# A mixture-of-experts visit with 16 slots of 512 rows and 6 slots of 256 rows instead of 22 slots of 512

### What is the reference?

```python
def reference(x, adj, gnn_weight, gnn_bias, Wr, br, ln_g, ln_b, W1, b1, W2, b2):
    # x (16, 512, 128), adj (16, 512, 512), 8 experts, hidden 512, float32
    g = adj @ (layernorm(x) @ gnn_weight) + gnn_bias
    x = x + g
    xt = layernorm(x).reshape(8192, 128)
    probs = softmax(xt @ Wr + br)
    top_p, top_idx = top_k(probs, 2)
    weights = top_p / top_p.sum(-1)
    xn = layernorm(xt)
    for e in range(8):                       # every expert, dense in the reference
        xe = xn * ln_g[e] + ln_b[e]
        y[e] = gelu_exact(xe @ W1[e] + b1[e]) @ W2[e] + b2[e]
    ffn = sum over the 2 chosen experts of weights * y[chosen]
    return x + ffn.reshape(16, 512, 128)
```

### What was edited?

Rows are counted in blocks of 256. Each expert's blocks are paired into full slots of 512 rows, and a block left over goes into a short slot of 256 rows (or a full slot left free); full slots beyond 16 are spread over two short ones. A visit still has 22 slots, now 16 full and 6 short. Short slots are every second slot of a stretch of 12: slots 4, 6, ..., 14 of the first visit, and slots 11, 13, ..., 21 of the second, so that all short slots of a visit have one parity and one of the two weight buffers. In a short slot every operation has 256 columns instead of 512, with two parts of 128 rows instead of four; the number of up and down matmuls is the same. The table takes more small DVE operations in more dependent steps, and what of it depends only on the slot number is computed in the graph stage (`plan_slots`). The diff, cut to its core:

```diff
     UT = 2 * Q
+    BLOCK = TILE // 2
+    BLOCKS = (TOK - (E - 1)) // BLOCK + E - 1
     VT = (TOK - (E - 1)) // TILE + E - 1
+    FULL = BLOCKS - VT
+    SHORT = VT - FULL
+
+    MIXED = (4, VT + 1 - 2 * SHORT)
+    assert (BLOCKS, VT, FULL, SHORT, MIXED) == (38, 22, 16, 6, (4, 11))
     TILES = K * VT
     REGION = TOK + TILE
...
 
+        def is_short(t):
+            k = t % VT - MIXED[t // VT]
+            return 0 <= k < 2 * SHORT and k % 2 == 0
+
+        def parts(t):
+
+            return J // 2 if is_short(t) else J
+
+        def size(t):
+            return parts(t) * P
+
+        def parts_before(t):
+            return sum(parts(i) for i in range(t))
+
         def tile_rows(t):
             w = WA if t < VT else WB
-            return xt[t % NS][:, 0:J * w].rearrange("p (j c) -> p j c", c=w)
+            return xt[t % NS][:, 0:parts(t) * w].rearrange("p (j c) -> p j c", c=w)
 
...
             return per * (t // slots + 1)
+
+        def sent_to(t):
+
+            return 16 * sum(parts(i) for i in range(t % NS, t + 1, NS))
...
                 sp.dma_start(tile_rows(t).rearrange("p j c -> p (j c)"),
-                             dram[bass.ds(row, TILE), :].rearrange("(p j) c -> p (j c)", j=J)).then_inc(xt_in[s], 16)
+                             dram[bass.ds(row, size(t)), :].rearrange("(p j) c -> p (j c)", j=parts(t))).then_inc(xt_in[s], 16)
                 sp.dma_start(bbuf[s][:, :], bpack[:, bass.ds(e, 1), :].rearrange("p o b -> p (o b)")).then_inc(bias_in[s], 16)
 
             for s in range(2):
...
                 if n >= NS:
-                    sp.wait_ge(sent[n % NS], nth(n - NS, NS, J * 16))
+                    sp.wait_ge(sent[n % NS], sent_to(n - NS))
...
                     act.wait_ge(h_done, HC * t + c + 1)
-                    act.activation(h[:, c, :], psH[c][:, :], ACT.Gelu, bias=bbuf[s][:, c:c + 1]).then_inc(gelu_done, 1)
+                    act.activation(h[:, c, 0:m], psH[c][:, 0:m], ACT.Gelu, bias=bbuf[s][:, c:c + 1]).then_inc(gelu_done, 1)
                     if 1 <= c <= 2:
                         act.wait_ge(gelu_done, HC * t + c)
-                        act.activation(h_hi[p][:, c - 1, :], h[:, c - 1, :], ACT.Copy).then_inc(hi_done, 1)
+                        act.activation(h_hi[p][:, c - 1, 0:m], h[:, c - 1, 0:m], ACT.Copy).then_inc(hi_done, 1)
 
             def copy_yT(t):
                 if t >= 1:
...
+                p, m = t % 2, size(t)
                 pe.wait_ge(w1_in[p], nth(t, 2, 16))
                 pe.wait_ge(x_split, 2 * t + 2)
                 for c in chunks:
                     if t >= 1:
                         pe.wait_ge(gelu_done, HC * (t - 1) + c + 1)
                     hi, lo = (w1buf[p][:, a, c * P:(c + 1) * P] for a in range(2))
-                    nc.tensor.matmul(psH[c][:, :], hi, x_hi[p][:, :], start=True, stop=False)
-                    nc.tensor.matmul(psH[c][:, :], hi, x_lo[p][:, :], start=False, stop=False)
-                    nc.tensor.matmul(psH[c][:, :], lo, x_hi[p][:, :], start=False, stop=True).then_inc(h_done, 1)
+                    nc.tensor.matmul(psH[c][:, 0:m], hi, x_hi[p][:, 0:m], start=True, stop=False)
+                    nc.tensor.matmul(psH[c][:, 0:m], hi, x_lo[p][:, 0:m], start=False, stop=False)
+                    nc.tensor.matmul(psH[c][:, 0:m], lo, x_hi[p][:, 0:m], start=False, stop=True).then_inc(h_done, 1)
 
             def down(t):
-                p = t % 2
+                p, m = t % 2, size(t)
...
-                    nc.tensor.matmul(psY[:, :], hi, h_hi[p][:, c, :], start=(c == 0), stop=False)
-                    nc.tensor.matmul(psY[:, :], hi, h_lo[p][:, c, :], start=False, stop=False)
-                    last = nc.tensor.matmul(psY[:, :], lo, h_hi[p][:, c, :], start=False, stop=(c == HC - 1))
+                    nc.tensor.matmul(psY[:, 0:m], hi, h_hi[p][:, c, 0:m], start=(c == 0), stop=False)
+                    nc.tensor.matmul(psY[:, 0:m], hi, h_lo[p][:, c, 0:m], start=False, stop=False)
+                    last = nc.tensor.matmul(psY[:, 0:m], lo, h_hi[p][:, c, 0:m], start=False, stop=(c == HC - 1))
                 last.then_inc(y_done, 1)
...
+            def plan_slots():
+
+
+                step(V.tensor_scalar(mixed_i[:, :, :, :], mixed_i[:, :, :, :], 1.0, float(2 * SHORT + 1), ALU.max, ALU.min))
+                after_steps()
+                step(V.tensor_scalar(shorts_i[:, :, :, :], mixed_i[:, :, :, :], 1, None, ALU.logical_shift_right))
+                after_steps()
+                step(V.tensor_copy(shorts[:, :, :, :], shorts_i[:, :, :, :]))
+                after_steps()
+                before_it = shorts[:, 0, :, :]
+                step(V.tensor_tensor(short[:, :, :], shorts[:, 1, :, :], before_it, ALU.subtract))
...
+                after_steps()
+                step(V.tensor_tensor(pair_0[:, :, :], pair_a[:, :, :], pair_b[:, :, :], ALU.add))
+                step(V.scalar_tensor_tensor(offset[:, :, :], second[:, :, :], float(BLOCK), short[:, :, :], ALU.mult, ALU.mult))
+                after_steps()
...
+                if u == 1:
+                    plan_slots()
...
-            entry(V.tensor_scalar(cnt_i[:, :, :], psCnt, float(TILE - 1), None, ALU.add))
+            entry(V.tensor_scalar(cnt_i[:, :, :], psCnt, float(BLOCK - 1), None, ALU.add))
             entry(V.tensor_tensor(pad_row[:, :, :], psCnt, region_of[:, :, :], ALU.add))
             settle()
...
+            entry(V.tensor_scalar(blocks_i[:, :, :], cnt_i[:, :, :], BLOCK.bit_length() - 1, None, ALU.logical_shift_right))
+            entry(V.tensor_scalar(pairs_i[:, :, :], cnt_i[:, :, :], TILE.bit_length() - 1, None, ALU.logical_shift_right))
+            settle()
+            entry(V.tensor_copy(units[:, :, 0, :], pairs_i[:, :, :]))
+            entry(V.scalar_tensor_tensor(units[:, :, 1, :], pairs_i[:, :, :], -2.0, blocks_i[:, :, :], ALU.mult, ALU.add))
...
+            pairs, odds = (t_end[:, :, n, E - 1] for n in range(2))
+            both = [P, 2, K]
+            entry(V.tensor_scalar(over[:, :], pairs, -float(FULL), 0.0, ALU.add, ALU.max))
+            entry(V.tensor_scalar(spare[:, :], odds, -float(SHORT), 0.0, ALU.add, ALU.max))
+            entry(V.tensor_tensor(t_start[:, :, :, :], t_end[:, :, :, :], units[:, :, :, :], ALU.subtract))
+            entry(V.tensor_scalar(free_1[:, :], t_end[:, 0, 0, E - 1:E], -1.0, float(FULL), ALU.mult, ALU.add))
+            settle()
...
+            entry(V.tensor_tensor(query[:, :, :, 1], odd_part[:, :, :], by_wide[:, :, :], ALU.add))
+
+            entry(V.tensor_scalar(need_of[:, :], need_1[:, :], float(MIXED[0] + SHORT - 1), float(SHORT + 1), ALU.max, ALU.add))
+            settle()
+            entry(V.tensor_tensor(query[:, :, :, 0], pair_0[:, :, :], by_used[:, :, :], ALU.add))
+            settle()
+            asked = query[:, :, :, :].rearrange("p c k l -> p c (k l)").unsqueeze(3).to_broadcast([P, 2, K * 2, E])
+
+            def lists(edge):
...
+            entry(V.tensor_tensor(tab[:, :, 2], eid[:, 0, :], eid[:, 1, :], ALU.not_equal))
+            entry(V.scalar_tensor_tensor(last_row[:, :], real[:, 0:1], float(TILE), tile_early[:, :], ALU.mult, ALU.subtract))
             entry(V.tensor_scalar(tab[:, 1, 3:4], need[:, :], 1.0, None, ALU.max))
-            entry(V.scalar_tensor_tensor(tab[:, 0, 3:4], row_1[:, 0:1], last_row[:, 0:1], tile_early[:, :], ALU.add, ALU.is_gt))
+            settle()
+            entry(V.tensor_tensor(tab[:, :, 0], row_12[:, :], row_3[:, :], ALU.add))
+            entry(V.tensor_scalar(tab[:, 0, 3:4], row_12[:, 0:1], last_row[:, 0:1], 0.0, ALU.add, ALU.is_gt))
...
             def split_h(t, c):
-                p = t % 2
+                p, m = t % 2, size(t)
                 if c == 0 and t >= 2:
                     dve.wait_ge(y_done, t - 1)
                 if c < 2:
                     dve.wait_ge(hi_done, 2 * t + c + 1)
                 else:
                     dve.wait_ge(gelu_done, HC * t + c + 1)
-                    V.tensor_copy(h_hi[p][:, c, :], h[:, c, :]).then_inc(h_split, 1)
+                    V.tensor_copy(h_hi[p][:, c, 0:m], h[:, c, 0:m]).then_inc(h_split, 1)
                     dve.wait_ge(h_split, 6 * t + (3, 5)[c - 2])
-                V.tensor_tensor(h_lo[p][:, c, :], h[:, c, :], h_hi[p][:, c, :].bitcast(FP32), ALU.subtract).then_inc(h_split, 1)
+                V.tensor_tensor(h_lo[p][:, c, 0:m], h[:, c, 0:m], h_hi[p][:, c, 0:m].bitcast(FP32), ALU.subtract).then_inc(h_split, 1)
...
-                for j in range(J):
+                for j in range(parts(t)):
                     V.scalar_tensor_tensor(sum_of(t, j), psYt[:, j * D:(j + 1) * D], tile_rows(t)[:, j, 0:1], sum_of(t, j),
                                            ALU.mult, ALU.add).then_inc(summed, 1)
```

More of the change, by code:

```diff
@@ L117, in build @@
         add_two = sb("add_two", [64, P], FP32R)
[L120 to L126, removed]
@@ new lines, in build @@
+        slot_i, turn_i, turn2_i = (sb(n, [P, 2, K], I32) for n in ("slot_i", "turn_i", "turn2_i"))
```

(76 more changed lines are left out.)

73 lines of the change are left out of this document (44 added, 29 removed).

### Where does the old version spend its time?

The page is one execution under the profiler, slowest core; times in us unless marked ns, Lnnn a source line. Parts: engine busy times, 40 slices in busy tenths (PEclk is TensorE's granted clock), DMA queues, the critical chain, the costliest instruction groups (busy, mean ns, idle before and its releaser), DMA issues. The chain is left out here.

```text
span 502.3 us, 8564 instructions
## 1 busy us (share of the span) xinstructions
PE 436.2 (87%) x2269; PEld 343.4 (68%) x2269; DVE 387.0 (77%) x1238; ACT 279.3 (56%) x505; POOL 260.4 (52%) x255
## 2 busy tenths in 40 slices
PE   3899999999994047999799999979999999999940
PEld 2566767767673036888688888857888888888830
DVE  6668788887779417899689999975899999999840
ACT  4666558647541034666646666635666666666610
POOL 1000434633645620476656777774377677777772
PEclk9999999999996558999999999997999999999995
DMA  8979689887942497269989799894977566775110
GB/s 251 302 223 320 221 278 341 268 285 255 348 158 72 169 379 274 81 170 258 345 235 300 230 288 309 285 338 133 312 252 265 178 232 212 235 236 166 36 52 2
DMA packets 61648, 116.73 MB, mean 232 GB/s; under 512 B 14372, under 2 KB 31482, under 8 KB 61600
## 3 DMA queue, kind: packets, MB, share of 16 engines
q1 hardware_dynamic: 50336, 90.73, 57.1%
q0 software_dynamic: 10112, 21.21, 12.1%
q10 hardware_dynamic: 1152, 4.26, 2.2%
HBM read 94.75 MB, written 43.85 MB: 276 GB/s over the span
## 5 line engine op out<-in xcount | busy, mean ns | idle before, releaser
L1026 DVE TENSOR_TENSOR h_lo<-h,h_hi 128x512 fp32r<-128x512 f32 x176 | 123.1, 701 | 28.8 <-ACT h_hi L517 25.8
L1093 POOL DMA_INDIRECT rows_b<-xt x88 | 96.5, 1096 | 69.0 <-DVE xt L1031 48.7
L514 ACT ACTIVATE h<-bank,bbuf 128x512 f32<-128x512 f32 x176 | 119.5, 687 | 17.2 <-PE bank L673 16.5
L1097 POOL DMA_INDIRECT out_dram<-xt x88 | 97.8, 1111 | 50.1 <-DVE xt L1031 28.7
L1080 POOL DMA_INDIRECT rows_a<-rows,slot x64 | 64.4, 1006 | 113.2 <-DVE rows L906 89.3
L523 ACT ACTIVATE yT<-bank,bbuf 128x512 f32<-128x512 f32 x44 | 30.3, 690 | 99.8 <-PE bank L685 99.8
L671 PE MATMUL bank<-x_hi,w1buf 128*128 128x512 f32 x176 | 71.8, 408 | 11.7 <-DMA w1buf<-w_dram 9.1
L683 PE MATMUL bank<-h_hi,w2buf 128*128 128x512 f32 x176 | 73.1, 415 | 0.0
L672 PE MATMUL bank<-x_lo,w1buf 128*128 128x512 f32 x176 | 70.9, 403 | 0.0
L673 PE MATMUL bank<-x_hi,w1buf 128*128 128x512 f32 x176 | 70.7, 402 | 0.0
L685 PE MATMUL bank<-h_hi,w2buf 128*128 128x512 f32 x176 | 69.2, 393 | 0.0
(11 more groups left out here) (165 smaller groups left out, 663.4 us busy)
## 6 DMA issues: line engine op xcount, KB each, us to landing
w1buf<-w_dram SPq DMA_DIRECT2D x44, 512.0 KB
w2buf<-w_dram SPq DMA_DIRECT2D x44, 512.0 KB
adj_sb<-in_adj_dram SPq DMA_DIRECT2D x16, 1024.0 KB, 6.5
xt<-rows_a SPq DMA_DIRECT2D x22, 520.0 KB, 6.0
xt<-rows_b SPq DMA_DIRECT2D x22, 516.0 KB, 4.4
rows_b<-pad_tile SPq DMA_DIRECT2D x9, 516.0 KB, 7.9
rows_a<-pad_tile ACTq DMA_DIRECT2D x8, 520.0 KB, 12.7
x_ring<-in_x_dram SPq DMA_DIRECT2D x8, 512.0 KB, 9.0
```

What stands on the lines that cost most here:

```text
L514: act.activation(h[:, c, :], psH[c][:, :], ACT.Gelu, bias=bbuf[s][:, c:c + 1]).then_inc(gelu_done, 1)
L1026: V.tensor_tensor(h_lo[p][:, c, :], h[:, c, :], h_hi[p][:, c, :].bitcast(FP32), ALU.subtract).then_inc(h_split, 1)
L1093: G.indirect_dma_start(out=rows_b, out_offset=bass.IndirectOffsetOnAxis(ap=index[:, j, :], axis=0), in_=tile_rows(t)[:, j, 2:WA], in_offse ...
L1097: G.indirect_dma_start(out=out, out_offset=bass.IndirectOffsetOnAxis(ap=index[:, j, :], axis=0), in_=sum_of(t, j), in_offset=None, bounds_ ...
```

### How fast was the old version?

| | before |
|---|---|
| median of 3 runs | 507.13 us (503.77 to 507.44) |
| the profiled execution | 504.12 us, span 502.3 us, mean granted TensorE clock 0.939 of full speed |
| busy, share of the span | PE 87%, PEld 68%, DVE 77%, ACT 56%, POOL 52% |
| first matmul of tile 0, and of tile 1 | 182.9 us, 191.4 us |
| start of the last up matmul | 475.2 us |
| scatters to rows_b and to the output | 88 of 1096 ns, 88 of 1111 ns |

### What was predicted before the run?

The prediction took TensorE to bound the tile stage, with dense DMA transfers limiting the first visit's gain. It summed 507 - 8 (first visit) - 14 (second visit) - 2 (tail) + 3 (table and plan) to about 486 us, range 475 to 499.

### Did it help?

Run time went down by 5.4%.

The changed kernel takes 479.03 us (median of 4 runs, 477.68 to 481.61) against 507.28 us (median of 4 runs, 503.77 to 508.62): a ratio of 0.9457, 95% interval 0.9415 to 0.9498, so 5.4% faster. The profiled execution took 480.33 us, with a span of 478.5 us.

What follows compares the result with a forecast made beforehand.

Steps and rivals of the forecast that it cites:

- TensorE sets the pace of the tiles: Tile stage from tile 1 on: TensorE sets its time, busy for 97.85 of 100 us, one full tile per 6.34 us.
- just fit: Vector work in the tile stage: 5.7 us per full tile, halving less than the columns, with perhaps 2 us lost in alternation.
- A short tile costs 3.8 us, 2.5 us less than a full one: Twelve of 44 tiles: about 3.8 us each instead of 6.34, saving 15 us a visit, 30 us in all.
- The estimate of 0.13 us for a matmul held up by its weight load: Short tiles' 24 matmuls on TensorE: 0.13 us per weight load, against 0.11 us for 256 columns.
- The first pass gives only part, in its stretch of short tiles, since transfers are dense there: First visit, tiles 4 to 15: DMA engines already all busy at 309 GB/s from 260 to 280 us; 8 of 15 us expected.
- each of the twelve short tiles brings 1 MB of weights of its own: Weight loads of short tiles: each brings its own expert's 1 MB, so bytes hardly fall while time should shrink by a fifth.
- Second pass 14 us: Second visit, where its short tiles lie: DMA share 0.42 at 137 GB/s leaves room, so 14 us gained.
- losses in the alternation: Alternating short and full tiles: perhaps 2 us lost, as vector work should only just fit.
- Tail 2 us: End of the kernel: the short last tile spares POOL two scatters of 1.1 us and their issue, 2 us gained.
- Table and plan 2 to 3 us: Ahead of the tiles: more dependent small DVE steps and the slot plan add about 2 to 3 us on the path.
- The other side, weights saturating both passes: Both visits: weight reloads saturate DMA queues, each short tile waits some 3 us, about 513 us; slower given 0.03.

### Why was the prediction right, and which terms were off?

The measured outcome: the kernel became 28 us faster, 507.28 to 479.03 us, because twelve of its 44 tiles have half the columns on TensorE and on VectorE, and the second of its two passes over the tiles was limited by just these engines. There 15.6 of the 23.8 us between the two profiles lie (131.0 to 115.4 us, from the first to the last bias copy of ScalarE, of which each tile has one). The first pass is held back by its transfers, whose bytes the change hardly alters, and gave 6.5 us (136.0 to 129.5 us). The forecast was 486 us, within 475 to 499; its mechanism held in the main, and its sum was 7 us short.

**TensorE sets the pace of the tiles: right in the second pass.** With the short tiles' matmuls put back to 512 columns and all else kept, the second pass went from 115.4 back to 128.6 us. With the columns halved alone, in the kernel before, it went from 131.0 to 122.9 us, and in the part with short tiles VectorE was then busy for 44.68 of 45.5 us. So about half of the gain there is the matmuls by themselves, 2.4 us come with the rest of the change by itself (131.0 to 128.6 us), and 5.1 us are only had with both, in good part since VectorE's whole work does not fit beside the narrow matmuls. The prediction said that vector work should "just fit"; it does, with VectorE busy for 44.77 of 50.4 us.

**A short tile costs 3.8 us, 2.5 us less than a full one: right.** Measured: 3.7 us (a pair of a short and a full tile takes 10.08 us, a full tile 6.34 us). The estimate of 0.13 us for a matmul held up by its weight load was 0.12 us. The Trainium skill's page "TensorE: Matmul & The Clock Gate", section "Back-to-back issue gap", gives the gap of an isolated matmul as N / 2.4 + 2.5 ns, which would be 109 ns at 256 columns and 216 ns at 512; this trace has 120 and 227 ns between matmuls that each have a weight load, 11 ns above it both times. For a stream of weight loads and matmuls, which is what runs here, the section states about 131 ns at 512 columns; the trace has 227 ns, and the measurement decides.

**The first pass gives only part, in its stretch of short tiles, since transfers are dense there: right, 8 us forecast, 6.5 us measured.** The five pairs of a short and a full tile take 64.5 us there, with the DMA engines busy for 0.91 of the time, and 50.4 us in the second pass. TensorE's waits for loaded rows grew from 2.9 to 10.3 us, and behind long waits it worked at its lower clock: it was busy for 116.67 us in the first pass and for 113.02 us with the same work in the second. The full tiles behind that stretch took 41.9 us before and after, at TensorE's pace. Two changes show that the bytes are the cause. Loading hardly any weights for short tiles took 6.6 us out of the first pass (the pairs took 57.5 us) and nothing out of the second, and the kernel took 472.79 us. Storing the eight tiles of padding rows (filler behind each expert's own, 516 KB each) later, beside the full tiles, took the pairs to 55.6 us and the full tiles from 41.9 to 50.6 us, with the kernel at 477.82 us: the waits went along with the bytes. Asking for the rows one tile earlier took the waits for rows to 0.3 us and raised those for weights to 8.4 us, with the kernel at 478.68 us. That alone would not rule out lookahead, as the queue that asks for both then stood 21.0 us, against 1.3 us, for row buffers to come free. With the matmuls of short tiles back at 512 columns the first pass was 128.8 us, no longer than with 256, but TensorE was then busy for 127.79 us of it: its own pace and the length that the transfers leave happen to be the same there.

One premise was too dear: that each of the twelve short tiles brings 1 MB of weights of its own. Leaving their weights out took 8.3 MB off the queue of loads, which is what eight of the twelve bring.

**Second pass 14 us: mis-sized by 1.6 us; passage between the passes not counted: 1.0 us.** The prediction allowed for losses in the alternation. There were few: TensorE was busy for 48.93 of 50.4 us.

**Tail 2 us: mis-sized, it was 3.5 us.** POOL issues a scatter every 1.28 us and is behind at the end. From the last bias copy to the last scatter it took 9.7 us before and 8.0 us after, about the part that the prediction counted. These are the lines of POOL's last scatter, before and then after:

```profile
492.80 0.97 POOL L1097 DMA_INDIRECT out_dram<-xt  x1 [0.30 <-issue]
```

```profile
470.86 0.97 POOL L1211 DMA_INDIRECT out_dram<-xt  x1 [0.30 <-issue]
```

The other 1.9 us lie between the issue of that scatter and the end of the span, and were not in the sum. This piece is 9.5 us in both profiles whose last tile has 512 rows (the kernel before, and the same with only its matmuls narrowed), and 7.6 to 7.7 us in all six whose last tile has 256 rows. So it does not go with the width of the matmuls; whether it goes with the short last tile itself, and what happens in it, is not shown.

**Table and plan 2 to 3 us: in the profiles 2.8 us, but that is not the table's price.** From its first to its last operation the table takes 3.9 us before and 6.1 us after. Yet the first up matmul starts at 182.86 us before and at 184.09 us after, 1.2 us later, and 1.0 us of that stood there before the table began (its first operation is at 163.61 and 164.59 us). The longer table mostly ran in the shadow of the wait for the first weights. The first bias copy of the kernel before with only its matmuls narrowed, which has the old table, came at 201.5 us; those of the five kernels with the new table that were tried beside the change came between 200.5 and 201.7 us. What the table costs is below that scatter.

**The sum was 7 us short in two ways.** The stages came to -21 us in the forecast and to -23.8 us between the two profiles. That these are near each other is in part luck: the first pass gave 1.5 us less than forecast, and the second pass, the passage and the tail gave 4.1 us more. The remaining 4 us are in no stage: the profile before took 504.12 us, 3.2 us under its median, and the profile after 480.33 us, 1.3 us over its own.

**The other side, weights saturating both passes, did not come.** The second pass moved 224 GB/s and waited 1.1 us for rows.

### What carries over to other kernels?

When work is made smaller in a loop that runs in two stages, cost each stage by its own limit, and look at the stretch in which the work shrinks. Here the one stage had DMA busy for 0.62 of its time and paid out nearly all that TensorE and VectorE saved; the other had 0.91 in that stretch and turned most of the saving into waits. When a load shows up as the wait, take bytes away or move them and look at whether the waits go along: that told bandwidth from lookahead here. A wait that only changes its name when a load is asked for earlier tells less, since the earlier request can make the queue stand for a free buffer (21.0 us here). Before halving one engine's work, look at the next busiest: with the matmuls halved alone VectorE took over at once, and 7.5 of the 15.6 us stayed out of reach.

### What did the runs show of the hardware?

A pass's mean rate hides what its parts can do. Over the whole first pass it was 255, 261, 262, 264, 266 GB/s in the kernel before, after, with wide matmuls, with the padding later and with the rows earlier, and 263 GB/s with narrow matmuls alone, at mean DMA shares of 0.82 to 0.87. In the changed kernel this is the mean of three parts: 151 GB/s at a share of 0.51 in its first 23 us, 263 GB/s at 0.91 with TensorE waiting in the next 64.5 us, and 319 GB/s at 0.94 with TensorE hardly waiting in the last 41.9 us. With the padding stored late the last 50.6 us ran at 326 GB/s and a share of 1.01, which is all engines busy, with waits. So neither 260 GB/s nor 0.85 is a limit, and the share of a stretch says more than its rate. The Trainium skill's page "DMA: Bandwidth & Descriptors", section "Measured (HBM→SBUF, 128 partitions, SWDGE, issued from GpSimd)", has 341 GB/s for a 1 MB transfer and 138 GB/s for one of 64 KB. No run here has such transfers by themselves; this mix, of 516 KB loads and stores and of scatters of 128 rows, reached 326 GB/s where the engines were busy throughout.

A wait of TensorE for a load costs more than its length: after one of 3.45 us matmuls of 512 columns were 0.43 us apart for some 4 us, and 0.23 us after that. Over the first pass this came to 3.7 us (116.67 against 113.02 us busy for the same work, at granted clocks of 0.97 and 1.00). With wide matmuls and no waits for rows the two passes were alike, 127.79 and 127.60 us at 1.00.

That halving the columns of matmuls with one weight load each would nearly halve their spacing (0.23 to 0.12 us) was not sure beforehand: a weight load shows 0.19 us in the records, but neighbours overlap, and down to 256 columns the load stays nearly hidden.
